# Diagonal attention blocks computed as upper squares, their lower squares turned on TensorE, and an output addition moved ahead of the low parts

**Profiler page.** The page is one execution under the profiler, slowest core; times in us unless marked ns, Lnnn a source line. Parts: engine busy times, 40 slices in busy tenths (PEclk is TensorE's granted clock), DMA queues, the critical chain, the costliest instruction groups (busy, mean ns, idle before and its releaser), DMA issues. The chain is left out here.

```text
span 2605.1 us, 33958 instructions
## 1 busy us (share of the span) xinstructions
PE 2520.6 (97%) x12584; PEld 1803.9 (69%) x12584; DVE 1456.9 (56%) x2307; ACT 1230.9 (47%) x2022; POOL 450.4 (17%) x415
## 2 busy tenths in 40 slices
PE   8999999999999999987999999999999999999998
PEld 6765556655665556543788778778888877777886
DVE  3355534555355634556437677675364667767744
ACT  3233443344333442345465555564655646546554
POOL 3111001100011001001002252351020114414301
PEclk9999999999999999998999999999999999999999
DMA  3000000000000000300221301404325032041141
GB/s 97 21 25 13 25 13 25 25 25 13 25 25 25 13 13 17 81 13 9 41 45 17 62 5 17 66 17 81 49 67 79 1 50 33 1 63 19 43 71 33
DMA packets 428930, 88.71 MB, mean 34 GB/s; under 512 B 343008, under 2 KB 428768, under 8 KB 428768
## 3 DMA queue, kind: packets, MB, share of 16 engines
q1 hardware_dynamic: 428768, 86.55, 16.7%
HBM read 27.78 MB, written 16.78 MB: 17 GB/s over the span
## 5 line engine op out<-in xcount | busy, mean ns | idle before, releaser
L1493 DVE TENSOR_TENSOR pg<-pexp,pg 128x1024 fp32r<-128x1024 f32 x256 | 327.4, 1279 | 440.5 <-ACT pg L1039 440.5
L1207 DVE TENSOR_REDUCE mpart<-psum 128x2 f32<-128x1024 f32 (+1 forms) x288 | 335.9, 1166 | 366.9 <-PE psum L633 290.8
L983 ACT ACTIVATE prob<-psum 128x1024 f32<-128x1024 f32 (+1 forms) x288 | 282.1, 982 | 436.8 <-PE psum L665 305.1
L1039 ACT ACTIVATE pg<-pexp 128x1024 fp32r<-128x1024 f32 x256 | 271.6, 1061 | 314.7 <-PE psum L528 313.6
L526 PE MATMUL psum<-pg,t_planes 128*128 128x512 f32 x1024 | 411.4, 402 | 2.2 <-DVE pg L1493 2.2
L528 PE MATMUL psum<-pg,t_planes 128*128 128x512 f32 x1024 | 405.0, 396 | 0.0
L527 PE MATMUL psum<-pg,t_planes 128*128 128x512 f32 x1024 | 404.7, 395 | 0.0
L526 PE MATMUL psum<-planes,w2h 128*128 128x512 f32 x576 | 261.4, 454 | 0.0
L526 PE MATMUL psum<-xn_planes 128*128 128x512 f32 x640 | 255.2, 399 | 0.4
L527 PE MATMUL psum<-xn_planes 128*128 128x512 f32 x640 | 250.4, 391 | 0.0
L528 PE MATMUL psum<-xn_planes 128*128 128x512 f32 x640 | 249.6, 390 | 0.0
(11 more groups left out here) (231 smaller groups left out, 4090.2 us busy)
## 6 DMA issues: line engine op xcount, KB each, us to landing
kept<-kept SPq DMA_DIRECT2D x496, 64.0 KB, 2.3
kept<-stash SPq DMA_DIRECT2D x144, 64.0 KB, 2.3
xin<-in_x SPq DMA_DIRECT2D x32, 256.0 KB, 3.2
obuf<-in_x SPq DMA_DIRECT2D x32, 256.0 KB, 2.7
after_layer<-obuf SPq DMA_DIRECT2D x32, 256.0 KB, 2.2
xt_a<-after_layer SPq DMA_DIRECT2D x4, 1024.0 KB, 8.4
xt_b<-after_layer SPq DMA_DIRECT2D x4, 1024.0 KB, 10.5
out_x<-xt_a SPq DMA_DIRECT2D x16, 256.0 KB, 3.0
```

The costliest lines, as they stand in the source:

```text
L983: a(prob[:, e % 4, :, w0:], psum[:, exp_bank(g, i):exp_bank(g, i) + 2, w0:], ACT.Exp).then_inc(S["exp_done"], 1)
L1039: a(Ph[:, n % 2], pexp[:, n % 2], ACT.Copy).then_inc(S["ph_ready"], 1)
L1207: red(mpart[:, 2 * tp:2 * tp + 2, kc], psum[:, bank:bank + 2, 0:width], AX.X, ALU.max).then_inc(S["s_drained"], 1)
L1493: tt(Pl[:, n % 2], pexp[:, n % 2], Ph[:, n % 2].bitcast(F32), ALU.subtract).then_inc(S["pl_ready"], 1)
```

**Starting point.**

| | before |
|---|---|
| device time, median of 3 (lowest to highest) | 2615.92 us (2606.42 to 2616.18) |
| the profiled execution's own time | 2606.85 us |
| its span | 2605.1 us |
| PE busy (TensorE matmul) | 2520.6 us, 97% |
| DVE busy (VectorE) | 1456.9 us, 56% |
| ACT busy (ScalarE) | 1230.9 us, 47% |
| POOL busy (GpSimd) | 450.4 us, 17% |
| energy matmuls, three lines, x1920 | 255.2 + 250.4 + 249.6 us |
| mean granted TensorE clock | 0.993 of full speed |

**Task.**

```python
def layer_1_or_3(x, gamma):                      # 4 batches; R = 2
    xs = x.reshape(B, C, h, R, w, R).transpose(0, 1, 3, 5, 2, 4).reshape(B, C * R * R, h, w)
    q = xs.reshape(B, C * R * R, hw)             # here 2048 rows of 256 values
    energy = jnp.einsum('bci,bcj->bij', q, q)    # 2048 x 2048
    d = jnp.sqrt(jnp.diagonal(energy, axis1=1, axis2=2))
    energy = energy / (d[:, :, None] * d[:, None, :])   # symmetric
    attn = jax.nn.softmax(energy, axis=-1)
    out = jnp.einsum('bcj,bij->bci', q, attn)
    return gamma * out + xs                      # (reshaped back)
```

**Patch.** In a block on the diagonal, tile number t0 (0 to 3) computes only its columns from t0 x 128 on; the t0 squares to the left of them are the transposes of squares that earlier tiles of the block computed, and TensorE turns them from the exponentials: from the tile's own buffer where that tile is at most two back, else from a copy that GpSimd set aside. ScalarE copies what was turned and takes the exponential of the rest; row sums have a fourth plane and are added in one reduction. The output addition of the third layer goes ahead of the low part on VectorE. Two row sums move by a few tiles, and GpSimd takes its jobs in another order.

```diff
+def set_aside(n):
+    y, ih, j = tile_of(n)
+    if diagonal(n) is None:
+        return []
+    return [k for k in range(j % TILES + 1, TILES) if place(y, ih, j - j % TILES + k) > n + 2]
...
 def energy(n):
...
+                own = diagonal(n)
+                t0 = j % TILES
                 for q in range(2):
...
+                    c0 = t0 * P if q == own else 0
                     i0 = ih * IHALF + q * CHUNK
                     for r in range(R):
-                        last = three(psum[:, pair + q, :], XNH[:, r, j * P:(j + 1) * P], XNL[:, r, j * P:(j + 1) * P],
-                                     XNH[:, r, i0:i0 + CHUNK], XNL[:, r, i0:i0 + CHUNK], r == 0, r == 1)
+                        last = three(psum[:, pair + q, c0:CHUNK], XNH[:, r, j * P:(j + 1) * P], XNL[:, r, j * P:(j + 1) * P],
+                                     XNH[:, r, i0 + c0:i0 + CHUNK], XNL[:, r, i0 + c0:i0 + CHUNK], r == 0, r == 1)
+                if own is not None:
+                    for t in range(t0):
+                        m = place(y, ih, j - t0 + t)
+                        if m >= n - 2:
+                            pe.wait_ge(S["p_ready"], m + 1)
+                            done = pexp[:, m % 2, own * CHUNK + t0 * P:own * CHUNK + (t0 + 1) * P]
+                        else:
+                            pe.wait_ge(S["kept_done"], kept_upto(m))
+                            done = aside[:, aside_at(t, t0):aside_at(t, t0) + P]
+                        last = tr(psum[:, pair + own, t * P:(t + 1) * P], done, ident[:])
                 last.then_inc(S["e_mm"], 1)
...
 def exponential(n):
...
-                mirrored = [block_of(n, q) in MIRRORED for q in range(2)]
-                if mirrored[0] == mirrored[1]:
-                    a(pexp[:, n % 2], psum[:, pair:pair + 2, :], ACT.Copy if mirrored[0] else ACT.Exp,
-                      accum_out=zsum[:, ih, j:j + 1]).then_inc(S["p_ready"], 1)
...
+                c1 = diagonal(n) * CHUNK + j % TILES * P if diagonal(n) is not None else c0
+                both = psum[:, pair:pair + 2, :].rearrange("p a n -> p (a n)")
+                if c1 > c0:
+                    a(pexp[:, n % 2, c0:c1], both[:, c0:c1], ACT.Copy, accum_out=zsum[:, 2, j:j + 1])
+                a(pexp[:, n % 2, c1:], both[:, c1:], ACT.Exp, accum_out=zsum[:, ih, j:j + 1]).then_inc(S["p_ready"], 1)
...
-            def layer_norm(b, f, pair):
-                n = GROUPS * b + f
-                dve.wait_ge(S["ot_mm"], n + 1)
+            def add_output(b, f, pair):
+                dve.wait_ge(S["ot_mm"], GROUPS * b + f + 1)
                 z = XTb[b % 2][:, f * CHUNK:(f + 1) * CHUNK]
                 tt(z, psum[:, pair + 1, :], z, ALU.add).then_inc(S["z2_ready"], 1)
+            def layer_norm(b, f):
...
@@ VectorE, tile n
+                for kind, b, f in turns_last(n):
+                    if kind == "oo" and f >= 1:
+                        add_output(b, f - 1, PAIR[kind, b, f])
                 if n < NT:
                     dve.wait_ge(S["ph_ready"], n + 1)
                     tt(Pl[:, n % 2], pexp[:, n % 2], Ph[:, n % 2].bitcast(F32), ALU.subtract).then_inc(S["pl_ready"], 1)
...
@@ GpSimd
             def keep_tiles(n):
                 y, ih, j = tile_of(n)
+                if set_aside(n):
+                    k0, k1 = set_aside(n)[0], set_aside(n)[-1]
+                    t = j % TILES
+                    c0 = diagonal(n) * CHUNK
+                    gp.wait_ge(S["p_ready"], n + 1)
+                    nc.gpsimd.tensor_copy(aside[:, aside_at(t, k0):aside_at(t, k1) + P],
+                                          pexp[:, n % 2, c0 + k0 * P:c0 + (k1 + 1) * P]).then_inc(S["kept_done"], 1)
```

More of the change, by code:

```diff
@@ L179, in turned_upto, with place, diagonal, aside_at @@
     return sum(block_of(m, q) in TURNED for m in range(n + 1) for q in range(2))
+def place(y, ih, j):
+    return PER * y + ih * KT + (SECOND.index(j) if ih else BLOCKS[0].index(j // TILES) * TILES + j % TILES)
+def diagonal(n):
+    y, ih, j = tile_of(n)
+    return j // TILES % 2 if j // TILES // 2 == ih else None
+def set_aside(n):
+    y, ih, j = tile_of(n)
+    if diagonal(n) is None:
+        return []
+    return [k for k in range(j % TILES + 1, TILES) if place(y, ih, j - j % TILES + k) > n + 2]
+def aside_at(t, k):
+    return (t * (2 * TILES - 1 - t) // 2 + k - t - 1) * P
 def kept_upto(n):
-    return sum(block_of(m, q) == KEPT for m in range(n + 1) for q in range(2))
+    return sum((block_of(m, 1) == KEPT) + (set_aside(m) != []) for m in range(n + 1))
 QUARTERS = [(0, 1), (2,), (3,)]
@@ L266, in build_program @@
         ln_s, ln_b = keep("ln_s", [P, C]), keep("ln_b", [P, C])
-        zsum = keep("zsum", [P, 3, KT])
+        zsum = keep("zsum", [P, 4, KT])
         with ExitStack() as one:
@@ L329, in build_program @@
             sg, ug, oT = sb("sg", [P, CHUNK]), sb("ug", [P, CHUNK]), sb("ot_sb", [P, CHUNK])
+            aside = sb("aside", [P, 6 * P])
         psum = ctx.enter_context(nc.psum_tensor("psum", [P, 8, CHUNK], F32))
@@ L757, in scales @@
             def scales(y, i, pair):
-                pe.wait_ge(S["gz_step"], 4 * (2 * y + i) + 4)
+                pe.wait_ge(S["gz_step"], 3 * (2 * y + i) + 3)
                 for q in range(2):
@@ L827, in energy @@
                         pe.wait_ge(S[part], 4 * y + {0: 2, 8: 3, 12: 4}[j])
+                own = diagonal(n)
+                t0 = j % TILES
                 for q in range(2):
-                    J, Q = block_of(n, q)
                     if turned(n, q) is not None:
                         continue
-                    if (J, Q) in MIRRORED:
+                    if block_of(n, q) in MIRRORED:
                         pe.wait_ge(S["kept_done"], kept_upto(behind(y, range(8, 12)) - 1))
                         for t in range(TILES):
-                            last = tr(psum[:, pair + q, t * P:(t + 1) * P], slots[:, KEPT_SLOT, t, (j % TILES) * P:(j % TILES + 1) * P], ident[:])
+                            last = tr(psum[:, pair + q, t * P:(t + 1) * P], slots[:, KEPT_SLOT, t, t0 * P:(t0 + 1) * P], ident[:])
                         continue
+                    c0 = t0 * P if q == own else 0
                     i0 = ih * IHALF + q * CHUNK
                     for r in range(R):
-                        last = three(psum[:, pair + q, :], XNH[:, r, j * P:(j + 1) * P], XNL[:, r, j * P:(j + 1) * P],
-                                     XNH[:, r, i0:i0 + CHUNK], XNL[:, r, i0:i0 + CHUNK], r == 0, r == 1)
+                        last = three(psum[:, pair + q, c0:CHUNK], XNH[:, r, j * P:(j + 1) * P], XNL[:, r, j * P:(j + 1) * P],
[10 more added lines that the diff above has]
+                        last = tr(psum[:, pair + own, t * P:(t + 1) * P], done, ident[:])
                 last.then_inc(S["e_mm"], 1)
@@ L1021, in exponential @@
                 act.wait_ge(S["e_mm"], energies_upto(n))
+                c0 = 0
                 if turned(n, 0) is not None:
                     a(pexp[:, n % 2, 0:CHUNK].rearrange("p (t i) -> p t i", t=TILES), slots[:, TURNED_TO[turned(n, 0)], :, cols], ACT.Copy,
-                      accum_out=zsum[:, 2, j:j + 1])
-                    a(pexp[:, n % 2, CHUNK:2 * CHUNK], psum[:, pair + 1, :], ACT.Exp, accum_out=zsum[:, ih, j:j + 1]).then_inc(S["p_ready"], 1)
-                    return
-                mirrored = [block_of(n, q) in MIRRORED for q in range(2)]
-                if mirrored[0] == mirrored[1]:
-                    a(pexp[:, n % 2], psum[:, pair:pair + 2, :], ACT.Copy if mirrored[0] else ACT.Exp,
-                      accum_out=zsum[:, ih, j:j + 1]).then_inc(S["p_ready"], 1)
-                else:
-                    a(pexp[:, n % 2, 0:CHUNK], psum[:, pair, :], ACT.Copy, accum_out=zsum[:, 2, j:j + 1])
-                    a(pexp[:, n % 2, CHUNK:2 * CHUNK], psum[:, pair + 1, :], ACT.Exp, accum_out=zsum[:, ih, j:j + 1]).then_inc(S["p_ready"], 1)
+                      accum_out=zsum[:, 3, j:j + 1])
+                    c0 = CHUNK
+                c1 = diagonal(n) * CHUNK + j % TILES * P if diagonal(n) is not None else c0
[3 more added lines that the diff above has]
+                a(pexp[:, n % 2, c1:], both[:, c1:], ACT.Exp, accum_out=zsum[:, ih, j:j + 1]).then_inc(S["p_ready"], 1)
             def exponential_high(n):
@@ L1234, in scale_factors @@
                 gcol = G1 if LAYERS[y][0] == 1 else G3
-                n = 4 * (2 * y + i)
+                n = 3 * (2 * y + i)
                 gz_ = gz[:, 8 * i:8 * i + 8]
                 dve.wait_ge(S["p_ready"], behind(y, range(8 * i, 8 * i + 8)))
-                tt(gz_, zsum[:, 0, 8 * i:8 * i + 8], zsum[:, 1, 8 * i:8 * i + 8], ALU.add).then_inc(S["gz_step"], 1)
+                red(gz_, zsum[:, :, 8 * i:8 * i + 8].rearrange("p a k -> p k a"), AX.X, ALU.add).then_inc(S["gz_step"], 1)
                 dve.wait_ge(S["gz_step"], n + 1)
-                tt(gz_, gz_, zsum[:, 2, 8 * i:8 * i + 8], ALU.add).then_inc(S["gz_step"], 1)
```

(22 more changed lines are left out.)

**Estimate beforehand.** The prediction took TensorE to bound the kernel's second part: 57 us saved by narrower columns, less 17 us turning, 9 us switching to multiplying and 5 us exposed waits, giving 2590 us, range 2573 to 2607 us.

**Effect.** The edit saved 1.3% of the run time.

The changed kernel takes 2579.89 us (median of 4 runs, 2574.23 to 2580.86) against 2613.48 us before (median of 4 runs, 2606.42 to 2616.18). The ratio is 0.9868, with a 95% interval of 0.985 to 0.9885: 1.3% faster.

A forecast was written before the change was run, and what follows sets the result against it.

The forecast's parts named there:

- TensorE is the bound, so the sum is one of TensorE time: Second part, from about 1250 us on: TensorE is busy 97% of the span, its jobs starting one right behind the other.
- Columns save 57 us: Narrow matmuls of the diagonal blocks: 1.78 us saved per block, 32 blocks, 57 us.
- turned squares take 17 us: Diagonal blocks: six turned squares per block, 192 at 0.088 us each, cost 17 us of TensorE time.
- changes of kind 9 us: TensorE switching from turning to multiplying: about 0.09 us each, 96 times, cost 9 us.
- 31 us net: Diagonal blocks: what the saved columns leave after turned squares and switches from turning to multiplying, 31 us, before exposed waits.
- The narrowest tile does not pay in full: Narrowest tile: matmuls at 130 columns start 0.11 us apart, not the 0.06 us of proportion.
- The turned squares wait little for the neighbouring exponential: Narrowed tiles: turning needs the previous tile's exponential, 1.27 us, mostly covered by 12 matmuls, 2.8 us, and the narrow matmuls.
- 5 us of waits get exposed: Turning's wait for the exponential: ScalarE's other work and GpSimd's copies expose some of it, allowed at 5 us.
- The output addition ahead of the low part counts for nothing, since VectorE has room: VectorE: moving the output addition ahead of the low part shifts work on an engine with room, worth nothing.
- Slower, if most narrowed tiles waited 0.6 us: Late ScalarE and GpSimd turns at most of 96 narrowed tiles: 58 us, about 2643 us; slower by over 0.5%, chance 0.08.
- No term for the moved row sums and for GpSimd's order of jobs: Row sums moved by a few tiles and GpSimd's reordered jobs: the prediction gave them no cost or gain.

**Why the prediction was right in the sum, and where a step of it was wrong.**

The forecast was 26 us less, 2590 us, with a range of 2573 to 2607 us; measured were 2579.89 us, 33.6 us less by the medians and 35.9 us less in the second part alone. The second part runs from the first apply matmul to the last one's end. TensorE's time outside its waits is that time less the idle time that the waits view lists, and the hosting passes are the four that have the third layer's work between their tiles.

The main cause is the squares. With the squares alone (and the row sums' fourth plane and single reduction, which belong to them), the rest as in the kernel before, the second part took 1316.8 us in place of 1342.1: 25.3 us less. The other cause is the place of the output addition on VectorE. With the addition alone put back behind the low part, the changed kernel's second part grew from 1306.3 to 1319.4 us: 13.1 us. The smaller moves, of two row sums and of GpSimd's order, cost 2.5 us: with them the squares without the addition's move took those 1319.4 us, without them 1316.8. So 25.3 - 2.5 + 13.1 = 35.9 us. The forecast had its 26 us from the squares alone; that the squares alone measured 25.3 us is in part luck, since errors in its terms cancel, and the addition came on top.

- *TensorE is the bound, so the sum is one of TensorE time.* Right: with the squares alone TensorE's time outside its waits fell by 28.8 us and the second part by 25.3 us.
- *Columns save 57 us, turned squares take 17 us, changes of kind 9 us: 31 us net.* The net was right, 28.8 us. Both sides were too large. The turned squares with their changes of kind were put at 0.8 us per block and measured 0.65 us in a block of the fourth pass; with the turning left out of the changed kernel, TensorE's time outside its waits was 18.3 us less, not 26. The columns of that block save 1.75 us, as forecast (1.78), but it is the best block of its pass, and the other three have 1.52, 1.32 and 1.71 us. Over all passes, the kernel before with the addition alone moved has 1319.1 us outside waits and the changed kernel without the turning 1273.2: the columns save 46 us, not 57. Some of what they free is taken by waits that the view does not list: these are 4.6 us longer in the second of these two kernels than in the first. Measured over the 32 blocks themselves, from start to start, the columns save 50 us and turning takes 19 us. Part of the 7 us that are missing from 57 is in the steps: without the turning, tiles of 384 and 256 columns have mean steps of 0.182 and 0.130 us, where 0.175 and 0.117 us were put. The two errors cancel, and that is luck.
- *The narrowest tile does not pay in full.* Right, and more than that: at 128 columns the starts are 0.11 us apart, at 256 columns 0.12, in the tiles around 1830 us. The Trainium skill, "TensorE: Matmul & The Clock Gate", section "Back-to-back issue gap", says that the spacing in a stream of weight loads and matmuls is set by both, and gives about 81 ns at 128 columns; the trace agrees that the spacing does not fall in proportion, and has 0.11 us for these fp32r matmuls.
- *The turned squares wait little for the neighbouring exponential; 5 us of waits get exposed.* The first half is right: no idle time at all stands ahead of the 192 turned squares. The size was near, 3.5 us more idle time with the squares alone, but the place was another: not the narrowed tiles, but the waits of the third layer's work in the hosting passes. With the squares alone, the waits at the turning of that layer's input grew from 9.6 to 11.4 us and those for GpSimd's inverse norms from 1.8 to 4.4 us.
- *The output addition ahead of the low part counts for nothing, since VectorE has room.* This step failed. VectorE is busy 56% of the span, but TensorE waited for this one result: the addition frees a pair of PSUM banks, and TensorE stood idle for 1.79 us ahead of the next turning of the third layer's input, which began 0.1 us behind the addition's end. With the addition alone moved ahead in the kernel before, idle time fell from 19.4 to 5.6 us and the second part by 17.4 us; on top of the squares it is worth 13.1 us, so the two gains overlap. The waits could be read before the result: 9.6 us at the turning of the third layer's input and 4.2 us at the spread scale factors.
- *Slower, if most narrowed tiles waited 0.6 us.* Did not happen: no turned square had idle time ahead of it.
- *No term for the moved row sums and for GpSimd's order of jobs.* Together they cost 2.5 us.

What the whole change did not get: 14.8 us of idle time are left, where the addition alone had come down to 5.6 us. Of these, 9.2 us stand ahead of the mirrored block's turning in the hosting passes: 6.4 us behind one product of VectorE (`t_planes`) and 2.8 us behind another (`stash`). With GpSimd's order alone put back in the changed kernel the 6.4 us vanished, and 4.4 us came in waits for GpSimd's inverse norms; the second part gained 1.5 us. An order with neither wait was not tried.

**What to carry to other kernels.**

When the bound engine waits at all, read what each wait is for, and cost a moved instruction by the buffer it frees, not by the load of its engine: one addition of 0.7 us, moved on an engine busy 56%, gave 13 of 36 us. Read the cost of a narrow matmul from start to start at its own width, and check a net gain by its two sides, since errors in them can cancel. When executions differ by their clock in a part that the change does not touch, compare the part that it does touch.

**What the runs showed of the hardware.**

VectorE and GpSimd slowed each other: the low part on VectorE took 1.23 us with no GpSimd operation beside it (at 1473.66 us in the changed kernel) and 2.33 us where a GpSimd addition was running as it began, and two row additions on GpSimd took 3.50 us in place of 2.56. The Trainium skill, "SBUF — State Buffer", section "SBUF: two separate sides", says that the two engines share one pair of ports under an exclusive lock, so that an operation of VectorE with two inputs in SBUF and one of GpSimd that reads SBUF exclude each other; this low part has two such inputs, and the trace agrees for that addition: the low part ended 1.1 us behind the end of the GpSimd addition (1562.55 + 2.33 against 1560.31 + 3.50 us), nearly its own 1.23 us. A small GpSimd operation did not hold it up. With GpSimd's order put back, the low part that began at 1560.95 us took 1.21 us beside this one, which ended 0.97 us after it had begun:

```profile
1560.59 1.33 POOL L1665 TENSOR_TENSOR rstd<-rstd,half 128x4 f32<-128x4 f32 x1
```

So the low part does not wait for the recorded end of every GpSimd operation; what makes the difference is not shown.

A matmul of 128 columns in fp32r took nearly as long from start to start as one of 256, 0.11 against 0.12 us around 1830 us, and each turned square added about 0.1 us to its tile. So the narrowest tile's last step from 256 to 128 columns gained next to nothing and cost one turned square more: with its turned squares, the tile of 128 columns took 1.44 us and the tile of 256 columns 1.40 us, from the last apply matmul ahead to the second one behind. A kernel that stops at 256 columns was not tried.
